# Involution on one Trainium2 core: tap matmuls of one group each, or of two groups with the second group's patch shifted by seven columns

## The edit

A block becomes 3 rows by 8 columns, its patch 9 by 14 = 126 pixels; a unit still has 24 positions and 352 blocks. Both groups' `w2` are added into one row of weights, the second group's 7 columns further on, so that one set of three matmuls makes both groups' bands in one bank of four. VectorE reads the bank first and cuts out the first group's band with a 0/1 column, then ScalarE reads the same bank for the second group. Partitions now hold (group, half image, image, channel); the second group's patches lie 7 places further on, and before each row of blocks GpSimd copies a patch's last 7 pixels to its front. ScalarE normalises the first group's 64 partitions, VectorE the second's. The first five rows' transposes run behind the taps, the other six among the products; normalisation for the next unit and its `x + y` move behind the evictions.

```diff
-BR, BC = 4, 6
+BR, BC = 3, 8
+HB = NBR // 2
@@ features: the two groups' weights in one row
+                pool.tensor_copy(w2_mix[:, :, 0:K1], raw[:, :, 1, last:last + K1]).then_inc(w2_mixed, 1)
+                pool.tensor_tensor(w2_mix[:, :, K1:W2_LEN], raw[:, :, 0, K1:W2_LEN], raw[:, :, 1, 0:W2_LEN - K1],
+                                   ALU.add).then_inc(w2_mixed, 1)
@@ involution, GpSimd
+                def wrap(u, c):
+                    if c == 0:
+                        pool.wait_ge(res_begun, 2 * u + 2)
+                    pool.wait_ge(xn_dve, 2 * u + (1 if BR * c + PR <= SPLIT else 2))
+                    if c > 0:
+                        pool.wait_ge(t_ready, u * TG + 2 * c)
+                    at = PC * BR * c
+                    end = xnq[64:P, :, at + PATCH:at + PATCH + K1]
+                    pool.tensor_tensor(xnq[64:P, :, at:at + K1], end, msk[64:P, 0:1, 0:1].to_broadcast([64, NBC, K1]),
+                                       ALU.mult).then_inc(wrapped, 1)
@@ involution, ScalarE
                     for k in range(POS):
-                        act.wait_ge(a_ready, u * (2 * POS) + (2 * k + 2))
-                        act.activation(cols2[:, :, 1, k // BC, k % BC, :], two_blocks(k, 1),
-                                       ACT.Identity, bias=b2u[:, 1, k:k + 1]).then_inc(a_act, 1)
-                        for s, g in transposes_after(k):
...
+                        act.wait_ge(a_dve, u * POS + (k + 1))
+                        act.activation(cols2[:, :, :, 1, k // BC, k % BC, :], blocks_of(k % APS), ACT.Identity,
+                                       bias=b2u[:, 1, k:k + 1], scale=own[:, 1, POS - 1 - k:POS - k]).then_inc(a_act, 1)
+                    for n in range(TG):
+                        c, half = n // 2, n % 2
+                        act.wait_ge(t_ready, u * TG + (n + 1))
+                        if c >= RING_T:
+                            act.wait_ge(c_ready, u * HB + (c - RING_T + 1))
+                        act.activation(xt[:, c % RING_T, 4 * half:4 * half + 4, :].rearrange("p n c -> p (n c)"),
+                                       tps[0:PATCH, n % 2, :], ACT.Identity).then_inc(t_copied, 1)
+                        if after and T_FREE[0] <= n + 1 < T_FREE[0] + 4:
+                            normalise(u + 1, 0, n + 1 - T_FREE[0])
+                        if new_images(after):
+                            split(after[0], n)
+                    if after:
+                        for piece in range(4):
+                            normalise(u + 1, 1, piece)
@@ involution, VectorE
+                        dve.wait_ge(a_ready, u * POS + (k + 1))
+                        dve.tensor_scalar(cols2[:, :, :, 0, k // BC, k % BC, :], blocks_of(k % APS),
+                                          own[:, 0, POS - 1 - k:POS - k], b2u[:, 0, k:k + 1], ALU.mult,
+                                          ALU.add).then_inc(a_dve, 1)
...
+                    if after:
+                        for h in range(2):
+                            add_y(u + 1, h)
+                    for c in range(HB):
+                        add_products(u, c)
+                        if after and c in (2, 3):
+                            for piece in (2 * c - 4, 2 * c - 3):
+                                normalise(u + 1, 0, piece)
+                        if after and c in (7, 8):
+                            for piece in (2 * c - 14, 2 * c - 13):
+                                normalise(u + 1, 1, piece)
@@ involution, TensorE
                 def taps(u, k):
-                    for g in range(2):
-                        if k >= 2:
-                            pe.wait_ge((a_dve, a_act)[g], u * POS + (k - 1))
+                    if k >= APS:
+                        pe.wait_ge(a_act, u * POS + (k - APS + 1))
...
                     for k in range(POS):
                         pe.wait_ge(r_lo_done, t * POS + (k + 1))
                         taps(u, k)
-                        for s, g in transposes_after(k):
-                            transposes(u, s, g)
+                    for c in range(RING_T - 1):
+                        transposes(u, c)
                     pe.wait_ge(a_act, u * POS + POS)
                     pe.wait_ge(a_dve, u * POS + POS)
-                    for s in range(2):
-                        for c in range(CG):
-                            products(u, s, c)
+                    for c in range(HB):
+                        products(u, c)
+                        if c + RING_T - 1 < HB:
+                            transposes(u, c + RING_T - 1)
```

More of the change, by code:

```diff
@@ L47 @@
 GC = C // GROUPS
+HB = NBR // 2
+HROWS = HB * BR
+XROWS = HROWS + 2 * HALO
+PITCH = PC * XROWS + K1
+FROWS = 2 * BR
+FCHUNKS = -(-H // FROWS)
 W2_AT = PC * (BR - 1) + BC - 1
@@ L678, in _, with band @@
                 pool.memset(rb[:, :, :, :, :], 0.0).then_inc(r_zeroed, 1)
+                def band(g):
+                    at = W2_AT + K1 * g
+                    return ones[:, g, at:at + PC * K1 - K1 * g].rearrange("o (i c) -> o i c", c=K1)[:, ::2, :]
+                pool.memset(ones[:, :, :], 0.0).then_inc(ones_set, 1)
+                pool.wait_ge(ones_set, 1)
+                for g in range(2):
+                    pool.memset(band(g), 1.0).then_inc(ones_set, 1)
+                pool.memset(ones[:, 1, 0:K1], 1.0).then_inc(ones_set, 1)
+                pool.wait_ge(w2_in, 16)
+                raw = w2_raw[:, :].rearrange("p (g e n) -> p g e n", e=2, n=W2_LEN)
+                last = W2_AT + PC * (K1 - 1)
+                pool.tensor_copy(w2_mix[:, :, 0:K1], raw[:, :, 1, last:last + K1]).then_inc(w2_mixed, 1)
+                pool.tensor_tensor(w2_mix[:, :, K1:W2_LEN], raw[:, :, 0, K1:W2_LEN], raw[:, :, 1, 0:W2_LEN - K1],
+                                   ALU.add).then_inc(w2_mixed, 1)
                 for b in range(B):
-                    pool.wait_ge(r_copied, (b + 1) * 4 * CHUNKS)
+                    pool.wait_ge(r_copied, (b + 1) * NBR)
                     pool.dma_start(r_dram[b], rb[:, b % 2, :, :, :].rearrange("p k r c -> p (k r c)"))\
@@ L707, in reduce, with batch @@
                     for h in range(2):
[L708 to L716, removed]
+                        rows = min(BR, H - FROWS * j - BR * h)
+                        src = rps[:, j % 4, BR * W * h:BR * W * h + W * rows].rearrange("p (i c w) -> p i w c", c=NBC, w=BC)
+                        dst = rb[:, s, 0:BC * rows, 2 * j + h, :].rearrange("p (i w) c -> p i w c", w=BC)
+                        act.activation(dst, src, ACT.Relu, bias=rbias[:, s:s + 1], scale=bsc[:, 2:3]).then_inc(r_copied, 1)
+                def batch(b, s, pair):
                     if exists(b - 1):
@@ L784, in add, with norm @@
                             dve.bn_aggr(mv1[:, t, :], st[:, t, :, :].rearrange("p j s -> p (j s)")).then_inc(mean1, 1)
-                def norm(b, s):
+                def norm(b, s, pair):
                     def step(ins, n):
@@ L814, in norm @@
                     dve.wait_ge(small_ps, b + 1)
-                    dve.tensor_copy(ab[:, b, :, :], cps1[:, 16:16 + 2 * PAIRS].rearrange("p (a n) -> p a n", n=2))\
-                        .then_inc(chain1, 1)
+                    scaled = cps1[:, 16:16 + 2 * PAIRS].rearrange("p (a n) -> p a n", n=2)
+                    if s == 0:
+                        dve.tensor_scalar(ab[:, pair, :, :], scaled, gsel1[:, 0:1], None, ALU.mult).then_inc(chain1, 1)
+                    else:
+                        dve.scalar_tensor_tensor(ab[:, pair, :, :], scaled, gsel1[:, 1:2], ab[:, pair, :, :], op0=ALU.mult,
+                                                 op1=ALU.add).then_inc(chain1, 1)
                     dve.tensor_scalar(rbias[:, s:s + 1], cps1[:, 64:65], bsc[:, 2:3], rsh[:, :], ALU.mult,
@@ L819, in norm, with batch @@
                     dve.wait_ge(chain1, b * CHAIN + 12)
-                def batch(b, s):
+                def batch(b, s, pair):
                     if exists(b - 1):
-                        norm(b - 1, 1 - s)
+                        norm(b - 1, 1 - s, pair)
                     for q in range(PIECES):
@@ L863, in batch @@
                     pe.wait_ge(w1_scaled, b * CT + CT)
-                    for j in range(CHUNKS):
-                        positive(pe, r_copied, b * (4 * CHUNKS) + 4 * (j - 3))
+                    for j in range(FCHUNKS):
+                        positive(pe, r_copied, b * NBR + 2 * (j - 3))
+                        n = min(FROWS * W, PX - FROWS * W * j)
                         for t in range(CT):
-                            last = pe.matmul(rps[:, j % 4, :], w1s[:, s, t, :], xs[:, s, t, N * j:N * j + N],
+                            last = pe.matmul(rps[:, j % 4, 0:n], w1s[:, s, t, :], xs[:, s, t, FROWS * W * j:FROWS * W * j + n],
                                              start=(t == 0), stop=(t == CT - 1))
@@ L912, in layer1_involution @@
         PP = POS // PARTS
-        TG = QBLK // 4
-        CG = QBR
+        TG = 2 * HB
```

(187 more changed lines are left out.)

286 lines of the change are left out of this document (121 added, 165 removed).

## The program it belongs to

```python
# x: (8, 256, 64, 64); 16 groups of 16 channels; K = 7
x = x + layer0(group_norm(x))
v = group_norm(x)
r = relu(batch_norm(einsum('bchw,oc->bohw', v, w1) + b1))        # 128 channels
wm = einsum('bchw,oc->bohw', r, w2) + b2                         # 16 groups x 49 weights per pixel
wm = wm.reshape(b, G, 1, K * K, h, w)
xu = unfold(v, K).reshape(b, G, GC, K * K, h, w)                 # zero-padded 7x7 windows
out = x + (wm * xu + eps).sum(axis=3).reshape(b, c, h, w)
```

## Where the time went without the edit

| what | value |
|---|---|
| time, median of 3 runs | 3697.3 us (3692.88 to 3698.51) |
| the profiled execution: its own time, its span | 3692.48 us, 3690.7 us |
| TensorE busy in the span | 3338.2 us, 90% |
| VectorE, ScalarE, GpSimd busy | 2550.7, 1445.7, 1211.4 us |
| VectorE evictions of tap results (line 1216), 768 | 581 ns each |
| stretch 3050 to 3100 us: TensorE, VectorE, ScalarE, GpSimd busy of 50 us | 47.13, 33.05, 31.78, 3.79 us |
| granted TensorE clock in that stretch, and from 2500 to 2550 us | 1.00, 0.86 |
| GpSimd's res tile (line 1076), 128x1024 | 1902 ns |
| ScalarE's normalisation (line 1098), 128x864, in 2500 to 3600 us | 1166 ns |

### Profiler output for the unedited kernel

The page is one execution under the profiler, slowest core; times in us unless marked ns, Lnnn a source line. Parts: engine busy times, 40 slices in busy tenths (PEclk is TensorE's granted clock), DMA queues, the critical chain, the costliest instruction groups (busy, mean ns, idle before and its releaser), DMA issues. The chain is left out here.

```text
span 3690.7 us, 100787 instructions
## 1 busy us (share of the span) xinstructions
PE 3338.2 (90%) x38192; PEld 2881.0 (78%) x38192; DVE 2550.7 (69%) x4525; ACT 1445.7 (39%) x2497; POOL 1211.4 (33%) x596
## 2 busy tenths in 40 slices
PE   5999999999999999999756759998899889989998
PEld 4888888888888888888623359997899789878898
DVE  5777777777777777776577546666566656666666
ACT  2121121211212121121156546666566656665665
POOL 3556556556656656656400010000000000000010
PEclk9999999999999999999867779999999999999999
DMA  5011020200202011000198543334333433342332
GB/s 132 21 47 37 21 63 21 67 18 21 66 18 67 21 39 45 19 20 21 64 367 318 214 130 86 92 94 121 87 89 89 131 81 89 89 133 70 92 89 76
DMA packets 134884, 310.28 MB, mean 84 GB/s; under 512 B 27040, under 2 KB 54944, under 8 KB 133536
## 3 DMA queue, kind: packets, MB, share of 16 engines
q1 hardware_dynamic: 115104, 256.94, 24.7%
q10 hardware_dynamic: 18432, 33.56, 2.4%
q0 software_dynamic: 1152, 17.30, 1.1%
HBM read 220.65 MB, written 87.06 MB: 83 GB/s over the span
## 5 line engine op out<-in xcount | busy, mean ns | idle before, releaser
L461 DVE SCALAR_TENSOR_TENSOR prod<-filt,bf,xn 128x512 f32<-128x512 f32 x1024 | 760.8, 748 | 407.0 <-PE filt L523 399.2
L1280 PE MATMUL aps<-r_hi,w2u 128*120 128x352 f32 x3072 | 908.6, 344 | 120.5 <-DVE cols L1216 53.0
L523 PE MATMUL filt<-x_hi,wf_lo 128*128 128x512 f32 x2304 | 907.0, 394 | 0.4 <-issue 0.4
L523 PE MATMUL filt<-x_hi,wf_hi 128*128 128x512 f32 x2304 | 901.4, 391 | 4.2 <-POOL x_lo L219 4.2
L523 PE MATMUL filt<-x_lo,wf_hi 128*128 128x512 f32 x2304 | 900.9, 391 | 0.0
L1216 DVE TENSOR_SCALAR cols<-aps,b2u 120x352 f32<-120x352 f32 x768 | 441.0, 581 | 361.1 <-PE aps L1280 359.6
L1113 ACT ACTIVATE cols<-aps,b2u 120x352 f32<-120x352 f32 x768 | 446.5, 581 | 587.8 <-PE aps L1280 587.6
L1280 PEld LDWEIGHTS aps<-r_hi,w2u 128*120 128x120 f32 x3072 | 545.5, 183 | 144.2 <-DVE cols L1216 69.9
L1076 POOL TENSOR_TENSOR res<-xq,ynu 128x1024 f32<-128x1024 f32 x64 | 121.7, 1902 | 1402.4 <-DMA out<-res 919.6
L285 ACT ACTIVATE fu_hi<-fused 128x512 fp32r<-128x512 f32 x128 | 81.0, 633 | 1210.1 <-DVE fused L401 1210.1
L523 PEld LDWEIGHTS filt<-x_lo,wf_hi 128*128 128x128 f32 x2304 | 433.1, 188 | 98.9
(11 more groups left out here) (126 smaller groups left out, 3299.7 us busy)
## 6 DMA issues: line engine op xcount, KB each, us to landing
yq<-y SPq DMA_DIRECT2D x384, 88.0 KB, 2.3
xn<-x SPq DMA_DIRECT2D x32, 1024.0 KB, 12.2
y<-ybuf ACTq DMA_DIRECT2D x128, 256.0 KB, 2.0
ys<-y SPq DMA_DIRECT2D x32, 1024.0 KB, 7.5
xs<-x SPq DMA_DIRECT2D x32, 1024.0 KB, 9.6
out<-res SPq DMA_DIRECT2D x256, 128.0 KB, 2.1
xq<-x SPq DMA_DIRECT2D x128, 176.0 KB, 3.1
xq<-x SPq DMA_DIRECT2D x128, 152.0 KB, 3.2
```

The costliest lines, as they stand in the source:

```text
L461: dve.scalar_tensor_tensor(prod[:, t, k, :].rearrange("p (h w) -> p h w", w=W), filt[:, (t * K0 + k) % RING, :].rearrange("p (h w) -> p h ...
L523: last = pe.matmul(dst, w(t), v(t), start=(n == 0), stop=(n == len(terms) - 1))
L1280: last = pe.matmul(aps[0:PATCH, k % 2, g, 0:2 * BLK], w2u[:, part, g, at:at + PATCH], r[:, k, :, :].rearrange("p s n -> p (s n)"), start=( ...
```

## Measured

Slower: a run takes 28.3% more time than it did.

| | before | after |
|---|---|---|
| time, median of 4 runs | 3697.0 us (3692.88 to 3698.51) | 4745.3 us (4737.94 to 4746.15) |
| ratio | | 1.2833, 95% interval 1.2811 to 1.2856 |
| profiled execution: own time, span | 3692.48, 3690.7 us | 4744.99, 4742.1 us |

The change made the kernel 28% slower. Both kernels reach the involution at about the same time (first tap matmul at 2150.8 us before, 2186.1 after), so all but some 35 us of the 1048 us is lost inside it.

What follows compares the result with a forecast made beforehand. TensorE bound the involution, 42 of 44.8 us per unit; afterwards the order would, at 40.5 to 41 us. Gaining 4 us per unit, 128 us over 32, less 25 us given back, gave 3594 us, between 3510 and 3685.

Steps and rivals of the forecast that it cites:

- the sum: One involution unit's order added up from its last product: 40.5 to 41 us, a gain of 4 us per unit.
- The step that failed: Involution unit after the change: TensorE needs only 30.4 us, ScalarE about 33, so the order sets the period.
- The halved taps: TensorE's tap matmuls in an involution unit: 23.3 us halved to 11.6 us, transposes and products left as they are.
- the first five rows' transposes: After the evictions: they wait for ScalarE's copies and, between rows, for GpSimd's wrap, about 6 us.
- the evictions: From a unit's last product: a pair of adds, 24 evictions at about 0.6 us and ScalarE's last one, 16 us.
- the six rows of products and transposes: Six rows at 0.85 + 0.87 us with ScalarE's normalisation in between, 11.5 us of a unit.
- the last five rows: End of a unit: the last five rows, delayed by VectorE's normalisation, take 7 us.
- The way to the other side that I named: TensorE, idle a quarter of each unit, loses its clock while wraps and copies serialise transposes: 46.5 us per unit, 3755 us.

## Looking back

### Why the prediction was wrong

It forecast 3594 us, 3% faster; the kernel took 4745 us, 28% slower.

- **The main cause was not in the sum.** The change rewrote how the involution's loads of x and y and its stores address DRAM: each moved 32 consecutive channels of one image and now moves two images of 16 channels, an outer dimension of two. While such loads ran, the DMA share was 0.14, about 2 of the 16 DMA engines, and the rate 54 GB/s, against 0.56 and 144 GB/s before; at that rate the 3.3 MB of a unit need some 62 us by estimate. With only the index order turned, channel outside and image inside, the same kernel took 3658 us: 1087 us for one index order. With the old kernel given an outer dimension of two it took 5492 us instead of 3697. With an outer dimension of four the share was 0.25 and the time of the changed kernel 4084 us. (The last two are one run each.)
- **The step that failed** is the one that said that no engine's sum sets the period any more and the order does, and then added up the order of TensorE, VectorE, ScalarE and GpSimd only. There was no term for the DMA, though the sync queue's transfers stood in the trace before and their patterns in the diff of the whole change. What the runs showed in its place: the loads set the period. With an outer dimension of two, 54 us pass from a unit's first load to its second `x + y`, which waits some 22 us for `y`; the products behind it wait too, the stores of that unit land late, and so the next unit's residual and loads start late: a period of 78.6 us, not 41.
- **The halved taps were as said.** Taps have left the chain of waits in the stretch that was read, and the matmul count of the taps fell from 4608 to 2304. With the index order of the transfers turned the kernel took 3658 us and was 1.0% faster than before (ratio 0.9903, interval 0.9882 to 0.9924), not the 2.8% forecast: a sound direction for the part of the change that I had priced, and about a third of the forecast gain. That 3658 us lies inside the stated range says little for the sum, since the range was wide.
- **The term that was too small** is, beside the missing one, that for the first five rows' transposes, put at 6 us. With the index order turned it was 9.4 us in a unit of 44.9: every row but the first waits for the wrap (GpSimd's copy of a patch's last 7 pixels to its front), one of which took 1.48 us behind VectorE's `x + y`, and three of the four sets of transposes between those waits took nearly twice their time, at a granted clock of 0.51. In a kernel that leaves the wraps out, and with them those seven pixels' part of the result, the term was 5.6 us, the period 41.1 and the time 3581 us, so the wraps with all that follows from them cost about 78 us. Of the other terms of the 44.9 us, the evictions took 16.0 us (forecast 16), the six rows of products and transposes 12.3 (11.5) and the last five rows 7.2 (7).
- **The way to the other side that I named**, a lost TensorE clock while wraps and copies serialise the transposes, was not the main cause. The clock did fall, to a mean of 0.837 over the span from 0.958, but it followed from the waits for DMA: with the index order turned it was 0.934 with no other change. On a small scale the way was real: it is what the term of 9.4 us shows. (By the prediction's own figures, 46.5 us per unit make about 3752 us, not 3755.)

### What to carry to other kernels

Read the diff of every DMA pattern as closely as that of the matmuls: transfers whose outermost dimension is 2 ran here at a DMA share of 0.14, about 2 engines of 16, though each filled 32 partitions. Putting the larger index outside gave the bandwidth back (share 0.60); beside the views only the select matrix and the group masks had to follow. When a sum of engine times falls below the old period, add the DMA as one more engine, by bytes per unit over the rate that the pattern allows. A short step on an otherwise idle engine, put between two sets of work of the critical one, costs its waits too and not only its own time: wraps of mostly 0.28 us lengthened a unit from 41.1 to 44.9 us here.

### What the runs showed of the hardware

- Issuing is slowed with the transfers: four loads of `y` took 10 to 12 us to issue with an outer dimension of two and 2.5 us with one of sixteen, so the queue itself fell behind.
- GpSimd's wrap of 64x56 took 0.28 us alone and 1.48 us when VectorE's `x + y` of 1.41 us, with both inputs in SBUF, had begun 0.07 us before it. The Trainium skill, page "SBUF — State Buffer", section "Who interferes with whom", says that a VectorE instruction with two SBUF inputs contends with a GpSimd instruction that reads SBUF; these rows agree.
- With the index order turned and the wraps in place, the granted clock was 0.51 in the stretch of the first rows' transposes, the lower of its two levels, 1.2 GHz, after 4 us in which TensorE had been busy for 2.1; it was 1.00 again in the next. Without the wraps it was 1.00 in the like stretch, 7 us in which TensorE was busy for 5.07. Windows of the kernel with the wraps (stretch, its length, busy PE, PEld, DVE, ACT, POOL with counts, clock, DMA share, GB/s):

```profile
3022.00:3026.00 4.00, 2.08 (x17) 1.61 (x15) 2.41 (x3) 3.35 (x7) 1.62 (x2) 1.00 0.75 223
3026.00:3033.00 7.00, 5.45 (x24) 4.65 (x24) 1.62 (x1) 3.23 (x6) 0.99 (x3) 0.51 0.13 27
3033.00:3046.00 13.00, 12.24 (x481) 10.37 (x482) 6.98 (x16) 9.58 (x18) 1.88 (x6) 1.00 0.10 21
```
